# An adapter, an attention block and an MLP on 8 cores: another passage into the MLP in pairs of tiles, another opening, softmax sums by pairs of steps

**Trace summary.** The page is one execution under the profiler, slowest core; times in us unless marked ns, Lnnn a source line. Parts: engine busy times, 40 slices in busy tenths (PEclk is TensorE's granted clock), DMA queues, the critical chain, the costliest instruction groups (busy, mean ns, idle before and its releaser), DMA issues. The chain is left out here.

```text
span 518.6 us, 7852 instructions; the slowest of 8 cores (512.6 to 518.6 us)
## 1 busy us (share of the span) xinstructions
PE 466.7 (90%) x3034; PEld 326.8 (63%) x3034; DVE 280.8 (54%) x587; ACT 199.0 (38%) x457; POOL 142.3 (27%) x112
## 2 busy tenths in 40 slices
PE   0583898998988999899999999999999979999996
PEld 0342576686767788544654564466677768888884
DVE  2539186395591099676586645446211775742443
ACT  2322614326105651144453445546551463432310
POOL 1061652704504420000001002002011774647400
PEclk9956799999999999999999996999999999999999
DMA  7942055092172599432256255100000552312002
GB/s 172 343 131 92 1 150 193 2 263 83 41 202 62 186 237 268 110 79 62 64 125 141 62 124 108 35 3 2 4 1 22 187 161 81 119 45 83 0 1 81
DMA packets 33608, 53.50 MB, mean 103 GB/s; under 512 B 3088, under 2 KB 10384, under 8 KB 33568
## 3 DMA queue, kind: packets, MB, share of 16 engines
q1 hardware_dynamic: 33504, 52.91, 37.0%
q0 software_dynamic: 32, 0.07, 0.3%
q10 hardware_dynamic: 34, 0.02, 0.0%
HBM read 40.27 MB, written 12.58 MB: 102 GB/s over the span
## 5 line engine op out<-in xcount | busy, mean ns | idle before, releaser
L1226 ACT ACTIVATE probs<-ps_s 128x256 f32<-128x256 f32 (+15 forms) x288 | 83.9, 379 | 108.8 <-PE ps_s L1362 105.4
L1257 DVE TENSOR_REDUCE mpart<-ps_m 128x1 f32<-128x512 f32 x72 | 48.0, 689 | 31.9 <-PE ps_m L109 31.8
L1353 PEld LDWEIGHTS ps_s<-q_stack,k_stack 98*128 98x128 f32 x288 | 48.6, 192 | 25.9 <-ACT probs L1226 19.7
L1353 PE MATMUL ps_s<-q_stack,k_stack 98*128 98x256 f32 (+15 forms) x288 | 64.5, 317 | 0.3 <-ACT probs L1226 0.3
L109 PE MATMUL ps_m<-k_stack,q_stack 96*128 96x512 f32 x120 | 54.6, 458 | 3.0 <-DVE mpart L1257 1.4
L1564 POOL TENSOR_TENSOR w_lo<-w_stage,w_hi 128x512 fp32r<-128x512 f32 x32 | 47.6, 1516 | 32.9 <-ACT w_hi L1579 32.9
L1201 POOL TENSOR_TENSOR cx<-o_sb,rec_b 128x512 f32<-128x512 f32 (+1 forms) x5 | 5.3, 1059 | 186.8 <-DVE rec_b L1297 186.8
L1260 DVE CUSTOM_DVE_ANT_0 junk_b<-ps_m,mask_keys 128x512 bf16<-128x512 f32 x48 | 32.5, 690 | 26.8 <-PE ps_m L109 26.2
L1376 PE MATMUL ps_o<-probs,v_all 128*32 128x256 f32 (+15 forms) x576 | 45.2, 386 | 0.2 <-ACT o_sb L1217 0.2
L1381 PE MATMUL ps_sum<-probs,ones 128*32 128x256 f32 (+15 forms) x576 | 43.7, 376 | 0.0
L109 PEld LDWEIGHTS ps_m<-k_stack,q_stack 96*128 96x128 f32 x120 | 23.2, 194 | 25.7 <-DVE mpart L1257 15.7
(11 more groups left out here) (216 smaller groups left out, 944.8 us busy)
## 6 DMA issues: line engine op xcount, KB each, us to landing
k_stack<-k_scratch SPq DMA_DIRECT2D x48, 256.0 KB, 4.9
k_scratch<-qk_out SPq DMA_DIRECT2D x16, 512.0 KB, 7.5
w_stage<-in_w SPq DMA_DIRECT2D x32, 256.0 KB, 3.3
xtf<-in_xt SPq DMA_DIRECT2D x4, 1024.0 KB, 7.4
xn<-in_x SPq DMA_DIRECT2D x4, 1024.0 KB, 12.0
q_stack<-q_scratch SPq DMA_DIRECT2D x12, 256.0 KB, 7.1
q_scratch<-qk_out SPq DMA_DIRECT2D x4, 512.0 KB, 9.7
nrm<-in_wk SPq DMA_DIRECT2D x1, 1024.0 KB, 15.6
```

The source lines that it names most:

```text
L1226: nc.scalar.activation(probs[n % PROBS][:, h, off:end], ps_s[(HG * n + h) % SCORE_BANKS][:, off:end], ACT.Exp, scale=SCALE).then_inc(exp_d ...
L1257: nc.vector.tensor_reduce(out, ps[:, :], AX.X, ALU.max).then_inc(unit_free, 1)
L1353: mm = pe.matmul(ps[:, off:end], ks[g % 2][0:MROWS, k // CT, h, k % CT * P:(k % CT + 1) * P], qs[g % 3][0:MROWS, h, off:end], start=True, ...
```

**Timings so far.**

| what | value |
| --- | --- |
| time, median of 3 runs | 520.77 us (519.47 to 522.63) |
| profiled execution: its time, the span of its slowest core | 520.4 us, 518.6 us |
| busy: TensorE, VectorE, ScalarE, GpSimd | 466.7, 280.8, 199.0, 142.3 us |
| 13 to 26 us: TensorE busy, granted clock | 6.80 us, 0.95 |
| 26 to 39 us: TensorE busy, granted clock | 11.38 us, 0.50 |
| 39 to 52 us: TensorE busy, granted clock | 4.87 us, 0.63 |
| 52 to 78 us: TensorE busy, granted clock | 23.82 us of 26, 0.87 |
| 260 to 350 us: TensorE busy, GpSimd busy, granted clock | 87.99, 6.33 us of 90, 0.94 |
| products into `ps_sum`, 225 to 240 us | 32 products, the instructions of four steps |

**Reference program.**

```python
def _L0_cond_ref(hidden_states, domain_id, ...):            # adapter, x is [2, 2048, 512]
    hidden = gelu(einsum('bsd,ad->bsa', hidden_states, down_W) + down_b)
    expert_out = einsum('bsa,boa->bso', hidden, expert_W[idx]) + expert_b[idx][:, None, :]
    hidden = where(valid, expert_out, hidden) + domain_emb[idx][:, None, :]
    x = einsum('bsa,da->bsd', hidden, up_W) + up_b + hidden_states
    return layernorm(x) * ln_gamma + ln_beta

def _L1_cond_ref(x, gate_score, ...):                        # 16 heads of 32, D_FF = 2048
    h = layernorm(x, gamma1, beta1)
    Q, K, V = (h @ W + b for W, b in ...)                     # split into heads
    scores = where(causal, einsum('bhqd,bhkd->bhqk', Q, K) / sqrt(32), -inf)
    attn = softmax(scores, axis=-1)
    ctx = einsum('bhqk,bhkd->bhqd', attn, V)                  # heads side by side
    x1 = x + ctx @ Wo + bo
    h2 = layernorm(x1, gamma2, beta2)
    x2 = x1 + gelu(h2 @ W1 + b1) @ W2 + b2
    return x + gate_score * (x2 - x)
```

**Modification.** In the opening, the low part of the first tokens goes ahead of the one-hot work on VectorE, the bias rows go from VectorE to GpSimd, a Gelu that nothing reads runs at the start of ScalarE's work, and TensorE gets 71 products of 128 columns that nothing reads. In attention, the first eight steps of the three undivided groups are taken by twos: GpSimd adds the second step's probabilities to the first's in one buffer (`pair`), and one set of four sum products stands for two. The first quarter of W1 and the residual with its bias are loaded and split during the last attention block. In the passage, the division of the left half moves into the MLP's block, the tiles go in the order 2, 3, 0, 1, are normalised and transposed in pairs, and the first two hidden blocks are computed for the right half of the tokens and then the left. Names: `DIVIDED` is the last division's number, `LEFT` the first 256 tokens, `halves_of[1]` the others.

```diff
@@ -466,6 +466,20 @@
             pool.indirect_dma_start(wexp_g[:, :], None, expert_t.rearrange("a e o -> (a e) o"),
                                     bass.IndirectOffsetOnAxis(ap=row_index[:, 0:1], axis=0)).then_inc(expert_loaded, 16)
 
+            pool.wait_ge(expert_loaded, 16)
+            pool.wait_ge(up_b_loaded, 16)
+            pool.memset(up_b[:, :].bitcast(F32), 0.0).then_inc(up_b_made, 1)
+            pool.wait_ge(up_b_made, 1)
+            pool.tensor_copy(up_b[0:1, :], row[0:1, R_UP_B, :]).then_inc(up_b_made, 1)
+            pool.tensor_copy(up_b[BIAS_ROWS - 1:BIAS_ROWS, :], row[BIAS_ROWS - 1:BIAS_ROWS, R_UP_B, :])\
+              .then_inc(up_b_made, 1)
+            pool.wait_ge(up_b_made, 3)
+            pool.tensor_tensor(up_b[BIAS_ROWS - 1:BIAS_ROWS, :], row[BIAS_ROWS - 1:BIAS_ROWS, R_UP_B, :],
+                                    up_b[BIAS_ROWS - 1:BIAS_ROWS, :].bitcast(F32), ALU.subtract).then_inc(up_b_made, 1)
+            pool.wait_ge(up_b_made, 4)
+            pool.tensor_copy(ones_r[:, :], sh.ones[0:BIAS_ROWS, 0:1].to_broadcast([BIAS_ROWS, P])).then_inc(up_b_made, 1)
+            pool.wait_ge(up_b_made, 5)
@@ -581,6 +595,8 @@
                 nc.scalar.activation(qk_out[i % RING][:, 0, :], ps_main[number[unit] % BANKS][:, :], ACT.Identity,
                                      bias=col[:, bias:bias + 1]).then_inc(qk_hi, 1)
 
+            act.wait_ge(ident_made, 4)
+            nc.scalar.activation(spare[:, :], sh.ones[:, 0:1], ACT.Gelu)
@@ -650,6 +666,12 @@
             nc.vector.tensor_tensor(wup4[1], stage[:, :, A:2 * A], wup4[0].bitcast(F32), ALU.subtract)\
               .then_inc(stage_split, 1)
 
+            for i in range(2):
+                k = slice(i * KD // 2, (i + 1) * KD // 2)
+                dve.wait_ge(xt_hi, i + 1)
+                ins = nc.vector.tensor_tensor(xts[1][:, k, :], xtf[:, k, :], xts[0][:, k, :].bitcast(F32), ALU.subtract)
+                ins.then_inc(xt_split if i else xt_half_split, 1)
...
+            def keep_busy(products):
+
+                for _ in range(products):
+                    pe.matmul(ps_main[0][:, 0:P], ident[:, :], ident[:, :], start=True, stop=True)
+
+            pe.wait_ge(ident_made, 4)
+            keep_busy(30)
             pe.wait_ge(stage_split, 1)
             down(0)
+            keep_busy(8)
             expert(0)
+            keep_busy(5)
             up(0)
             down(1)
+            keep_busy(16)
             expert(1)
-            pe.wait_ge(ident_made, 4)
+            keep_busy(12)
             pe.wait_ge(y_done, TT)
             transposes(0)
...
+    def in_pair(n):
+
+        b, k = steps[n]
+        return blocks[b][2] - blocks[b][1] == OWN and k < len(range(0, OWN, OWN_ROWS)) // 2
+
+    closing = [n for n in range(len(steps)) if in_pair(n) and steps[n][1] % 2]
+    pair_number = {n: i for i, n in enumerate(closing)}
...
+                if b == last_block[2] + 1:
+
+                    sp.wait_ge(pv_done, last_step[b - 1] + 1)
+                    sp.dma_start(late.bo[:, :], rows[:, R_BO, :]).then_inc(bo_loaded, 16)
+                    for i in range(KD):
+                        sp.dma_start(in_values(v_all, 2, i), in_parts(w1[i * P:(i + 1) * P, 0:D])).then_inc(w1_loaded, 16)
...
+            def prepare_mlp():
+
+                pool.wait_ge(bo_loaded, 16)
+                pool.wait_ge(x0_loaded, 16 * KD)
+                for t in range(QT):
+                    pool.tensor_tensor(in_parts(late.x1[:, t, :]), in_values(v_all, 1, t), in_parts(late.bo[:, :]), ALU.add)
+                pool.wait_ge(wo_split, KD)
+                for i in range(KD):
+                    pool.wait_ge(w1_hi_done, i + 1)
+                    pool.tensor_tensor(in_values(late.v_r, 0, i), in_values(v_all, 2, i),
+                                       in_parts(late.w1_hi[:, i, :].bitcast(F32)), ALU.subtract)
+
+            def add_pair(n):
+
+                first, second = probs[(n - 1) % PROBS], probs[n % PROBS]
+                i, end = pair_number[n], blocks[steps[n][0]][2]
+                pool.wait_ge(exp_done, HG * n)
+                if i:
+                    pool.wait_ge(pv_done, closing[i - 1] + 1)
+                pool.tensor_copy(pair[:, :, offset(n - 1):offset(n)], first[:, :, offset(n - 1):offset(n)])\
+                    .then_inc(pair_added, 1)
+                for h in range(HG):
+                    pool.wait_ge(exp_done, HG * n + h + 1)
+                    pool.tensor_tensor(pair[:, h, offset(n):end], first[:, h, offset(n):end], second[:, h, offset(n):end],
+                                       ALU.add).then_inc(pair_added, 1)
+
+            for n, (b, k) in enumerate(steps):
+                if n in pair_number:
+                    add_pair(n)
+                if b and k == LAG + 2:
+                    divide(b - 1)
+                    if b - 1 == last_block[2]:
+                        prepare_mlp()
...
+                    if in_pair(n - PROBS):
+                        act.wait_ge(pair_added, (HG + 1) * (pair_number[n - PROBS + (n % 2 == 0)] + 1))
+                if b == last_block[2] + 1 and 2 * KD <= k < 3 * KD:
+                    i = k - 2 * KD
+                    act.wait_ge(w1_loaded, 16 * KD)
+                    nc.scalar.activation(in_parts(late.w1_hi[:, i, :]), in_values(v_all, 2, i), ACT.Copy).then_inc(w1_hi_done, 1)
...
+                if b and k == (1 if in_pair(n) else 0):
                     pe.wait_ge(sum_turned, b)
                 last = n == last_step[b]
                 for h in range(HG):
@@ -1377,9 +1436,16 @@
                                    probs[n % PROBS][:, h, off:end], start=(k == 0), stop=last)
                 if between:
                     unit(between[0])
-                for h in range(HG):
-                    mm = pe.matmul(ps_sum[h * DH:(h + 1) * DH, off:end], ones[:, :], probs[n % PROBS][:, h, off:end],
-                                   start=(k == 0), stop=last)
+                if n in pair_number:
+                    pe.wait_ge(pair_added, (HG + 1) * (pair_number[n] + 1))
+                    off = offset(n - 1)
+                    for h in range(HG):
+                        mm = pe.matmul(ps_sum[h * DH:(h + 1) * DH, off:end], ones[:, :], pair[:, h, off:end],
+                                       start=(k == 1), stop=last)
+                elif not in_pair(n):
+                    for h in range(HG):
+                        mm = pe.matmul(ps_sum[h * DH:(h + 1) * DH, off:end], ones[:, :], probs[n % PROBS][:, h, off:end],
+                                       start=(k == 0), stop=last)
                 mm.then_inc(pv_done, 1)
...
-            keep_streaming(ps_m[len(units) % RING], 14)
...
+        turned = {1: [banks[0][:, 0, :], banks[0][:, 1, :], banks[1][:, 0, :], banks[1][:, 1, :]],
+                  0: [banks[2][:, 0, :], banks[2][:, 1, :], banks[3][:, 0, :], banks[3][:, 1, :]]}
...
+            pool.wait_ge(rec_turned, DIVIDED)
+            pool.wait_ge(o_taken, DIVIDED)
+            pool.tensor_tensor(late.cx[:, LEFT], late.o_sb[:, LEFT], late.rec_b[:, LEFT], ALU.mult).then_inc(cx_done, 1)
+            pool.wait_ge(cx_done, DIVIDED)
+            pool.tensor_copy(cts[0][:, LAST_G, LEFT], late.cx[:, LEFT]).then_inc(ct_hi, 1)
+            pool.wait_ge(ct_hi, DIVIDED)
+            pool.tensor_tensor(cts[1][:, LAST_G, LEFT], late.cx[:, LEFT], cts[0][:, LAST_G, LEFT].bitcast(F32), ALU.subtract)\
+                .then_inc(ct_split, 1)
...
+            inverse_std(2)
+            inverse_std(3)
+            inverse_std(0)
+            for i in range(2):
+                k = slice(2 * i, 2 * i + 2)
+                pool.wait_ge(ht_hi, KD)
+                pool.wait_ge(htf_done, KD)
+                pool.tensor_tensor(hts[1][:, k, halves_of[1]], htf[1][:, k, :], hts[0][:, k, halves_of[1]].bitcast(F32),
+                                   ALU.subtract).then_inc(low_right, 1)
+            inverse_std(1)
+            for n in range(KD, len(pieces)):
                 piece_low(n)
...
+            nc.scalar.activation(late.o_sb[:, LEFT], late.ps_o[:, LEFT], ACT.Copy).then_inc(o_taken, 1)
             act.wait_ge(col_loaded, 16)
+            normalise(2)
+            normalise(3)
+            affine(1)
             normalise(0)
-            for n in range(2):
-                piece_hi(n)
-            for t in range(1, TT):
-                normalise(t)
-                affine(t - 1)
-                if t < TT - 1:
-                    piece_hi(1 + t)
-            affine(TT - 1)
-            for n in range(TT, 2 * KD):
+            piece_hi(KD)
+            normalise(1)
+            piece_hi(KD + 1)
+            affine(0)
+            for n in range(KD + 2, 2 * KD):
...
+            def h_whole(pair):
+
+                dve.wait_ge(tr_done, turn_of[pair] + 1)
+                for k in (2, 3, 0, 1):
+                    if k == 0:
+                        dve.wait_ge(ht_hi, KD * turn_of[pair] + 2)
```

(133 more changed lines are left out.)

151 lines of the change are left out of this document (72 added, 79 removed).

**Effect.** The kernel now needs 2.7% less time.

The changed kernel took 506.72 us (median of 4 runs, 504.14 to 509.9), the kernel before 521.7 us (median of 4 runs, 519.47 to 522.86): a ratio of 0.9729, with an interval of 0.9692 to 0.9767. The forecast was 498 us with a range of 488 to 510. The profiled execution took 504.14 us.

A forecast was written before the change was run, and what follows sets the result against it. Bounds: in the opening, the chain from first tokens to transposes; in attention, TensorE's work; in the passage, the steps to the first output product. Gains 6 + 8 + 9 = 23 us, so 498 us, range 488 to 510.

The forecast's parts named there:

- Passage: Attention's end to the hidden layer: projections under the last division, no bias additions, half-token hidden work; first output product 9 us earlier.
- Attention: Attention, TensorE busy 88 of 90 us: the narrower of each pair of wide sums goes; 8 us counted.
- the sum products taken away: Attention: narrower product of each pair, 3.0 us at 480 columns down to 2.1 at 288, four widths, 10.2 us.
- the additions were taken as free: Attention: nearly idle GpSimd pays four additions a pair at about 1.26 us, 5 us beside some 7.5 for two steps.
- Opening: First tokens to the transposes: earlier low part, early Gelu and higher clock would give 10 us; 6 us counted.
- the order of the work: Opening: moving the first tokens' low part ahead of the one-hot work takes up to 2.4 us off the chain.
- the table load: Opening: the early Gelu takes the 1.28 us table load off the chain.
- a higher granted clock: Opening: unread products lift the clock from 0.50 and 0.63, worth about 6 us over first products, expert and up projection.
- the second tokens, which land no earlier: Opening: they still land at 30.1 us, and GpSimd treats them (4.64 us) ahead of the first inverse deviation.
- The way to a slower kernel: Attention: single pair buffer makes a loop, 9.7 us against 7.5; twelve pairs cost 26 us, about 531 us; slower 0.04.

**Why the prediction was right in direction and range, and where it was too large.**

The forecast was 498 us, a gain of 23 us; measured were 506.72 against 521.7 us, 15 us, inside the range of 488 to 510. **The main cause of the gain is the new passage from attention to the MLP:** from the last values of attention to the first output product it took 27.5 us on every core, before 34.9 to 36.3 us (35.3 on the median core), and with the passage alone, opening and sums as before, it took the same 27.5. The MLP behind it took 81.9 us instead of 83.7 in both. Together that is 9.6 us.

- **Passage, 9 us forecast, 7.8 measured: right.** The argument was that projection runs while the last division is under way, that bias additions leave the passage, and that hidden work starts on half of the tokens. With the projections held back until the division was done, the passage took 31.2 us, so the first of these alone is worth 3.7 us. The other two were not tried apart.
- **Attention, where one set of sum products now stands for two steps, 8 us forecast, 2.6 measured: this step failed, by two terms.** First, the sum products taken away were sized by their busy rows, 10.2 us. Rows of products that run into one another count their overlap: with the additions left out and the products as in the changed kernel, attention was 7.0 us shorter than without pairs, first score to last. In the step that lost the widest set, the time from one step's first exponential to the next fell from 4.85 to 4.10 us, and the next step, whose set had grown by 32 columns, rose from 4.20 to 4.28: a gain of 0.67 us where the row of 480 columns, 3.0 us in three groups, says 1.0. Second, the additions were taken as free because GpSimd had time for them. It had, but they gave back 3.1 us through others. VectorE's copy of the reciprocals in the second group of heads took 1.50 us instead of 0.43 beside them, and TensorE waited 2.03 us behind it: on a core whose clock did not fall the step there took 5.56 us, without the additions 4.47. In the third group the step with that copy (0.84 us) took 3.78 us instead of 3.32, and a division of 3.2 us ahead of a pair in GpSimd's order made TensorE wait 1.47 us, in a step of 4.30 us instead of 2.63. More was lost where the clock fell: after the wait in the second group five cores ran at a granted clock of 0.50 for 3.4 us. Attention took 171.3 us on the three cores whose clock did not fall there, 172.7 to 175.2 on the others. In three further kernels with the same attention (without the unread products, with the projections held back, with the second tokens asked for earlier) its median was 174.0 to 174.2 us, so the pairs are worth between 1 and 4 us.
- **On that copy, the Trainium skill, page "SBUF — State Buffer", section "Who interferes with whom",** says that a VectorE copy in a mode that uses two ports and a GpSimd instruction shut each other out for a whole instruction. The trace agrees: the copy began at 264.49 us, an addition ran from 264.50 to 265.70, and the copy ended 0.29 us after it, 1.50 us in all; with the additions taken out it took 0.43 us.
- **Opening, 6 us forecast, 3.8 measured: the gains came nearly as argued, and the landing of the second tokens took more of them than was allowed for.** The argument was 10 us from the order of the work, the table load and a higher granted clock under the 71 products that nothing reads, cut to 6 by the second tokens, which land no earlier. The last residual sum of the first window did end 8.7 us earlier on the median core (29.3 us, before 38.0), and some 5 us of that hang on the unread products: without them it ended at 34.4 us. But the second tokens came at 29.7 us, before at 29.5. TensorE stood idle before the second down projection, 4.67 us on the slowest core, and its products went at half pace, with the unread products ahead of it or not; and VectorE, whose order puts the second tokens' hidden values ahead of the second norm, waited 1.6 us for them. So at the first key product 4.9 of the 8.7 us were gone, where about 4 were allowed for, and the unread products brought next to nothing in the end: without them it came at 53.8 us instead of 53.5. With the second tokens asked for ahead of 2 MB of other loads, 4.2 us came back: the first key product came at 49.3 us, and the kernel took 500.2 us.
- **MLP, nothing forecast, 1.8 us measured, which is luck.** No work of TensorE was moved out of this stretch, and TensorE waits for nothing in 78 us of it; a product follows the last after 227 ns instead of 233. The change moved the weight buffers to other addresses in on-chip memory; whether that is the reason was not tried.
- **The way to a slower kernel, a loop through the one pair buffer, did not come about:** an addition took 1.01 us on average and 1.22 at 480 columns, not 1.26, and TensorE waited for a pair once on each core, 1.46 to 1.47 us.

With 0.3 us lost in the four windows the parts come to 23 - 1.2 - 5.4 - 2.2 + 1.8 - 0.3 = 15.7 us; the measured medians are 15.0 us apart and the median cores of the two profiles 17.0. What is left is within the spread of the changed kernel's own runs, 504.14 to 509.9 us.

**What to carry to other kernels.**

What a product is worth is read from the distance between the steps that hold it, not from its busy row, when products run into one another: here 7.0 us instead of 10.2. Work given to an idle engine is not free before one has looked at what its neighbour does in the same microseconds and what stands behind it in that engine's order. A faster chain is worth only what the next load leaves of it: in the opening 8.7 us shrank to 3.8 until the second tokens were asked for earlier. In a passage between two stages, look for products that need only part of what the stage waits for: here the projection of the half that was already divided, worth 3.7 us.

**What the runs showed of the hardware that was not expected.**

- A VectorE copy of 128x512 went from 0.43 to 1.50 us beside GpSimd additions; a wait of 2 us on TensorE was then followed by a granted clock of 0.50 on five of eight cores.
- The same float32 product of 512 columns had a pace of 233 ns before and 227 ns after in the MLP, at a granted clock of 1.00; with the new passage the MLP took 81.9 us on every core of every profile.
- A granted clock of 0.81 stood on all eight cores of the changed kernel twice, for 8 to 15 us, and on four cores of the kernel with the passage alone for 161 us, in which core 2 did 855 of TensorE's products and core 0, at 1.00, did 959. The Trainium skill, page "TensorE: Matmul & The Clock Gate", section "Seeing it yourself", tells of a limit of peak current that takes a whole die to 13/16 of the clock while the load lasts. Here two cores of each die stood at 0.81 while the other two were at 1.00, and the clock came back while the products went on; so the measurement differs from that in both points. What set it off in these executions stays open.
